# Four more tiles normalised during the fused Q-K product, and one ring of six row buffers in layer 1

### What is the reference?

```python
# layer 0
x = x + _layernorm(attn0(_layernorm(x)))     # softmax(tril(Q K^T)/32) over all 2048 keys; out = sum_k(A) * V
x = x + _layernorm(ffn0(_layernorm(x)))      # r * ((relu(xk W_k^T))^2 W_v^T), xr/xk mix each row with the row before
# layer 1
x = x + _layernorm(attn1(_layernorm(x)))     # 16 heads of 64, X + gelu(A) Wpost
x = x + _layernorm(ffn1(_layernorm(x)))      # silu(x Wg^T) * (x Wu^T), then Wd^T, hidden width 3072
```

### What does the change do?

It has two parts. While M is made, tiles 8 to 11 are prepared, one in every fourth of the 16 chunks, with the running estimate moved on by each chunk; `tile_step(T)` then prepares tile T + 12 in place of T + 8. And the two buffers `b_vs` for V rows of layer 1 join the four `b_t` buffers that keys, Q and K use: one ring of six, from the ninth taker on.

```diff
             else:
                 DVE.wait(t)
                 ev[b] = DVE.inc(v.tensor_copy(dst, src))
+            if n % 4 == 0:
+                prep(8 + n // 4)
             n += 1
+            B.tick(8 * U)
...
-        if T + 8 < 32:
-            prep(T + 8)
-        elif T < 26:
+        if T + 12 < 32:
+            prep(T + 12)
+        elif 24 <= T < 26:
             A2.prep1(0, 2 * (T - 24))
...
-        self.vs = [B.sb(f"b_vs{i}", D, BF16) for i in range(2)]
+        vs = [B.sb(f"b_vs{i}", D, BF16) for i in range(2)]
...
-        self.t2 = [B.sb(f"b_t{i}", D, BF16) for i in range(4)]
+        self.t2 = [B.sb(f"b_t{i}", D, BF16) for i in range(4)] + vs
...
     def t2_take(self):
-        k = self.t2_n % 4
+        n = self.t2_n
         self.t2_n += 1
+        k = n % 4 if n < 8 else (n - 8) % 6
         return k
...
-        vs = self.vs[T % 2]
-        B.ACT.wait(t, self.vs_free[T % 2])
+        k = self.t2_take()
+        vs = self.t2[k]
+        B.ACT.wait(t, *self.t2_free[k])
         ta = B.act(vs[:], bank, AF.Identity)
         self.pair_free[i] = [ta]
         B.SP.wait(ta)
-        self.vs_free[T % 2] = B.kvq_tok[(s, "v", i_)] = B.slot(f"dVs{T % 2}").dma(B.nc.sync.dma_start(
+        B.kvq_tok[(s, "v", i_)] = B.slot(f"dQs{k}").dma(B.nc.sync.dma_start(
...
+        self.t2_free[k] = [B.kvq_tok[(s, "v", i_)]]
```

More of the change, by code:

```diff
@@ L659, in __init__ @@
         self.w_tok = {}
-        self.t2_free = [[] for _ in range(4)]
+        self.t2_free = [[] for _ in range(6)]
         self.t2_n = 0
@@ L672, in __init__ @@
         self.th_free = None
-        self.vs_free = [None, None]
         self.x2_tok = {}
```

### What did one profiled run look like?

The page is one execution under the profiler, slowest core; times in us unless marked ns, Lnnn a source line. Parts: engine busy times, 40 slices in busy tenths (PEclk is TensorE's granted clock), DMA queues, the critical chain, the costliest instruction groups (busy, mean ns, idle before and its releaser), DMA issues.

```text
span 3360.0 us, 54664 instructions; the slowest of 8 cores (3318.4 to 3360.0 us)
## 1 busy us (share of the span) xinstructions
PE 3110.6 (93%) x19462; PEld 1222.3 (36%) x19462; DVE 1565.3 (47%) x2808; ACT 1853.1 (55%) x1948; POOL 667.9 (20%) x1157
## 2 busy tenths in 40 slices
PE   6899898999999988669999999999999999999998
PEld 2444443444444432223333333333333333333333
DVE  2456676655565534344344354354354344444431
ACT  2344433333333337776676776776776776776511
POOL 1244535322223220020030030030120120110301
PEclk9899998999999999889999999999999999999987
DMA  7244648344444431663344353354253344343332
GB/s 169 82 151 132 176 113 188 99 127 108 118 132 107 105 104 63 152 151 124 124 135 136 107 155 123 106 162 131 92 162 131 106 148 132 118 136 116 103 122 69
DMA packets 226906, 421.44 MB, mean 125 GB/s; under 512 B 84048, under 2 KB 108624, under 8 KB 225488
## 3 DMA queue, kind: packets, MB, share of 16 engines
q1 hardware_dynamic: 213936, 378.10, 35.5%
q0 software_dynamic: 12704, 39.85, 7.5%
HBM read 357.06 MB, written 104.86 MB: 137 GB/s over the span
## 4 chain that ended last, share of the span: by engine, by line
PE 73%; DVE 8%; ACT 7%; issue 5%; DMA 4%; POOL 2%; SPq 0%; DVEq 0%; POOLq 0%; ACTq 0%; another core or an unknown queue 0%
PE ps L1373 11%; PE ps L1385 11%; PE ps L763 9%; PE ps L1421 9%; PE ps L756 7%; PE p_t L1190 7%; PE ps L1172 6%; ACT c_pt L95 5%; PE p_n L1197 4%; PE ps L520 3%; PE ps L366 2%; PE ps L1316 2%; PE p_n L461 1%; DMA c_v<-s_v 1%; PE p_t L209 1%
## 5 line engine op out<-in xcount | busy, mean ns | idle before, releaser
L95 ACT ACTIVATE c_pt<-ps,negm 128x1024 bf16<-128x1024 f32 x1024 | 1075.3, 1114 | 224.0 <-PE ps L1174 222.9
L1172 PE MATMUL ps<-c_q,c_k 64*128 64x512 bf16 x1024 | 330.4, 386 | 95.8 <-ACT c_pt L95 80.7
L1373 PE MATMUL ps<-c_h,c_wg 128*128 128x512 bf16 x1536 | 375.8, 389 | 16.7 <-DMA c_h<-c_h 16.7
L1385 PE MATMUL ps<-c_h,c_wu 128*128 128x512 bf16 x1536 | 372.8, 387 | 0.0
L1421 PE MATMUL ps<-c_wd,c_hh 128*128 128x512 bf16 x1536 | 363.3, 391 | 5.5 <-DVE c_o L1322 3.2
L1174 PE MATMUL ps<-c_q,c_k 64*128 64x512 bf16 x1024 | 332.8, 388 | 0.0
L1190 PE MATMUL p_t<-c_pt,c_v 128*64 128x512 bf16 x2048 | 323.6, 396 | 1.4 <-DVE c_pvs L1208 1.1
L1379 DVE SCALAR_TENSOR_TENSOR c_th<-c_th,ps 128x512 f32<-128x512 f32 x192 | 132.0, 688 | 400.6 <-ACT c_th L95 400.6
L151 POOL TENSOR_SCALAR c_pof<-c_pof 128x1 f32<-128x1 f32 x32 | 6.6, 206 | 1377.5 <-DVE c_pof L144 1377.5
L95 ACT ACTIVATE c_th<-ps 128x512 f32<-128x512 f32 x192 | 114.7, 597 | 296.5 <-PE ps L1373 274.8
L1391 DVE TENSOR_TENSOR c_hh<-c_th,ps 128x512 bf16<-128x512 f32 x192 | 131.0, 682 | 217.5 <-PE ps L1385 215.9
(11 more groups left out here) (201 smaller groups left out, 4365.5 us busy)
## 6 DMA issues: line engine op xcount, KB each, us to landing
c_wg<-s_wg SPq DMA_DIRECT2D x192, 256.0 KB, 2.7
c_wu<-s_wu SPq DMA_DIRECT2D x192, 256.0 KB, 3.0
s_x<-r_xt SPq DMA_DIRECT2D x64, 512.0 KB, 3.8
c_k<-s_k SPq DMA_DIRECT2D x64, 512.0 KB, 4.8
c_v<-s_v SPq DMA_DIRECT2D x64, 512.0 KB, 5.9
r_xa<-x SPq DMA_DIRECT2D x32, 512.0 KB, 5.2
r_xt<-x SPq DMA_DIRECT2D x32, 512.0 KB, 4.1
r_xa<-s_x SPq DMA_DIRECT2D x32, 512.0 KB, 4.8
```

The costliest lines, as they stand in the source:

```text
L95: return self.ACT.inc(self.nc.scalar.activation(*a, **k))
L1172: nc.tensor.matmul(bank[:, 0:512], k_[0:64, tc * 128:(tc + 1) * 128], q_[0:64, :], start=True, stop=True, tile_position=(0, 0))
L1373: ins = nc.tensor.matmul(pA, self.wg[j][:, dc * 128:(dc + 1) * 128], self.h3[:, dc * TG:(dc + 1) * TG], start=(dc == 0), stop=(dc == DC - 1))
L1385: ins = nc.tensor.matmul(pB, self.wu[j][:, dc * 128:(dc + 1) * 128], self.h3[:, dc * TG:(dc + 1) * TG], start=(dc == 0), stop=(dc == DC - 1))
```

### How fast was the old version?

| what | value |
| --- | --- |
| time of the kernel, slowest core | 3344.2 us |
| the profiled execution, own time | 3361.03 us |
| its span | 3360.0 us |
| PE busy | 3110.6 us, 93% |
| ACT busy | 1853.1 us, 55% |
| DVE busy | 1565.3 us, 47% |
| POOL busy | 667.9 us, 20% |

### Faster or slower?

Change in run time: -0.37%.

The changed kernel takes 3329.7 us against 3344.2 us: a ratio of 0.9963, with a 95% interval of 0.9950 to 0.9976. It is 14.5 us faster, clear of the noise, and far inside 2%. Executions in which a whole die ran slow, some with a mean granted clock near 0.81 on its four cores, are left out of every time and count here.

What follows compares the result with a forecast made beforehand. TensorE was taken to set the time where the change acts first, waiting in order in the first tile steps. The terms 10 + 3 + 3 + 5 = 21 us gave 3323 us, with a range of 3304 to 3341 us.

Steps and rivals of the forecast that it cites:

- The 10.1 us of transpose waits between 60 and 240 us go almost wholly.: First tile steps: TensorE's transpose waits, 8.9 us for r_h and 1.2 us for statistics, go almost wholly: 10 us.
- 3 us of the lost clock come back there.: Between 100 and 200 us: about a third of the clock's loss of 10 us comes back, 3 us.
- 3 us more where the second sequence starts.: Around 350 to 420 us: four short steps lose their preparation, an estimated 3 us more.
- 5 us from the ring of six.: At layer 1's first V rows: with six buffers they wait for no store, up to 8 us, 5 counted.
- The steady groups and the third phase do not change.: Steady groups behind the first V rows wait for no store: nothing changes there, nor in the third phase.
- The feared slower side: V rows queue behind Q and K stores; eight groups stall 8 us each, 3408 us; slower by over 2%: 0.02.

Runs made afterwards that it cites:

- the lead given back: Against the kernel before: tiles 8 to 11 prepared while M is made, steps 0 to 3 prepare nothing, steps 4 to 23 tile T + 8, no ring; ratio 0.9979.
- four load buffers: The whole change plus a fourth buffer for the loads of x that feed the preparation (tiles 0 to 31); ratio 0.9955 to the kernel before.

### Why was the prediction right in its time, and wrong in most of its parts?

The forecast of 3323 us, no change beyond 2% and a little faster, was near the measured 3329.7 us; the sum behind it was 21 us for a measured 14.5 us. That it came so near is luck: of its four terms, 10, 3, 3 and 5 us, three measured nothing and one about three times its size, and some 5 us of the gain have no term. The main cause of the measured gain is this: every preparation of a tile that leaves a short tile step for the stretch in which M is made frees a little over 2 us on TensorE's path, and four left. With the tile part alone, all cores with an undisturbed clock ended 8.8 us earlier on average, and the second sequence's stretch, from its first to its last scores, fell from 195.6 to 187.1 us. With the preparations taken out of steps 0 to 3 instead of 20 to 23, they ended 9.0 us earlier. The M stretch is part of the cause: with the same lead bought by double preparations in steps 12 to 15, the second sequence started 8.6 us later and only 3.5 us of gain were left.

That accounts for about 9 of the 14.5 us. Where the other 5 or so come from stays open. One thing that moves the time of the slowest core is its clock: in 20 of the 25 further executions of the kernel before, two neighbouring cores ran part of the program at a granted clock of about 0.81, and these took 3356.5 us on average, the five others 3339.9 us. But the executions behind the 3344.2 us took 3342.3 to 3345.3 us, less than any with such a pair, so the pair does not explain them; the clocks of their cores are not on record. Without a pair, the changed kernel took 3332.6 us on average (11 executions), 7 us less than those five.

How often such a pair appeared changed with the kernel. It was there in 20 of 25 executions of the kernel before, in all 6 with the ring alone and in 4 of 5 with the lead given back: 30 of 36. With the longer lead, it appeared in 2 of 21 (whole change, tiles alone, four load buffers; 2 of 15 if only the chips of the first group are counted), and in 2 of 6 with the lead gained in steps 12 to 15. What the first group has in common, and the others have not, is TensorE's 4.1 us wait near 358 to 374 us; in two of the three profiled executions with slow pairs the low clock begins a few us behind that wait, on three pairs. In the third, the profile of the kernel before, it begins near 3205 us, a few us behind another wait, of 5.9 us, which the changed kernel has as well (6.0 us). Core 1 of the kernel before, a line of its timeline and two windows:

```profile
3196.74 3.39 PE L1373 MATMUL ps<-c_h,c_wg 128*128 128x512 bf16 x8 [5.92 <-DMA c_h<-c_h]
...
3202.00:3205.00 3.00, 3.00 (x16) 1.35 (x14) 1.24 (x2) 1.25 (x2) 0.00 (x0) 1.00 0.54 175
3205.00:3210.00 5.00, 5.00 (x21) 1.99 (x20) 1.69 (x4) 1.07 (x2) 2.35 (x1) 0.81 0.53 193
```

In each of these executions other cores have the same wait and no long low clock behind it. That the wait of 4.1 us brings the low clock on is thus made likely by counts and two traces, and is not shown.

The steps of the prediction, one by one:

- **"The 10.1 us of transpose waits between 60 and 240 us go almost wholly."** This step failed. They were 10.0 us in the kernel after, with the longer lead, and 9.9 us with a fourth load buffer as well. The reasoning was that the transpose is pulled forward ahead of its data because its tile started one step earlier. But a longer lead moves every tile, and each of the first steps still prepares one: the r_h of the tile that step 1 prepares is scaled late because ScalarE takes its work in program order and stands behind the scaling of a_vp (rows of V, scaled by their own norm), which waits for GpSimd. The Trainium skill, "TensorE: Matmul & The Clock Gate", section "Architectural detail: the array is 16× 32×32, not 1× 128×128", says that ScalarE and VectorE are strictly first in, first out; the trace agrees, with r_h's factors ready at 124.65 us and its scaling at 128.37 us in the kernel with a fourth load buffer. Only when steps 0 to 3 prepared nothing did the waits shrink, from 10 to 3.9 us, and then the second sequence started 10.2 us earlier.
- **"3 us of the lost clock come back there."** Nothing came back: 0.88 in both windows, as before, since the gaps that precede the dips stayed.
- **"3 us more where the second sequence starts."** The mechanism was right and the term too small: it measured 8.5 to 9.3 us. Two waits, together 5.3 us, went, and behind the longer one eight matmuls had taken 3.62 us in place of 1.89 us; the rest is preparation work out of steps that it lengthened. The prediction rests on the waits of 60 to 240 us; those of 240 to 500 us, 10.5 us for r_h in the kernel before, are not among its rows.
- **"5 us from the ring of six."** It measured nothing: +0.4 us with the ring alone. The V rows' stall was one face of a busy DMA stretch. The queue of SP was held 8.85 us by the issue of one load (8.58 us before), the next load took 8.40 us to land, and TensorE waited 10.8 us in place of 8.0 us.
- **"The steady groups and the third phase do not change."** This held: from the first to the last K product of layer 1 it is 749.9 us before, 751.9 us after, and 749.7 us in the second profile of the whole change. The feared slower side, V rows queuing behind Q and K in every group, was not seen.

One small thing was missed that cancels itself. M starts 2.5 us earlier with the preparations in its stretch (64.0 against 66.5 us), most likely because the issue of three loads of r_xt, at 53.38 us in the kernel before, then stands behind later work in the order of SP and no longer runs beside the last weight load, for which TensorE had waited 2.6 us. The four groups of transposes in the stretch (0.45 us each, start to start) and a wait of 1.7 us for instruction issue behind M, seen on the profiled core, use that up: the first scores start at 116.0 against 115.7 us.

### What carries over to other kernels?

When work is moved ahead "to hide it", count what stays in each step, not the lead: a longer lead alone removes no wait that the in-order engines make within the step, and the gain appears where steps end up with less work. Put the moved work where the other engines are idle, since the same work in fuller steps gave back 8.6 of 12.0 us here. Where a stall sits in a stretch with DMA near full, a buffer more for one of its victims may only choose the next victim, as here; and with eight cores look at all spans, because the slowest can tell of the clock rather than of the change.

### What did the runs show of the hardware?

- Besides full speed and the lower level, a third granted clock occurs: about 0.81 of full speed, for about 150 us, on two neighbouring cores while the other cores of the same die and moment read 1.00. In the window from 3200 to 3300 us of the kernel before, core 1 shows 0.82 and core 2 shows 1.00:

```profile
3200.00:3300.00 100.00, 98.99 (x382) 40.78 (x381) 33.01 (x48) 15.46 (x25) 2.35 (x1) 0.82 0.40 127
...
3200.00:3300.00 100.00, 98.75 (x449) 42.37 (x447) 30.40 (x47) 16.58 (x26) 6.69 (x8) 1.00 0.34 111
```

  The Trainium skill, "TensorE: Matmul & The Clock Gate", section "Seeing it yourself", describes a peak-current limiter that takes a whole die to 13/16 of the clock (0.8125) once three of its cores run dense matmuls. The level agrees with these rows (0.79 to 0.83). The extent does not: here two of four cores stayed at it, and in most executions of the changed kernel none of the eight did, though the profiled core multiplies for 93% of its span. In the profiled executions all four cores of a die were at it only for short spells, in that of the changed kernel, where cores 4 to 7 read 0.81 to 0.85 from 330 to 335 us and cores 0 and 3 read 1.00. Core 6, then core 0:

```profile
330.00:335.00 5.00, 5.00 (x27) 2.37 (x25) 1.52 (x3) 3.36 (x4) 2.43 (x8) 0.81 0.93 227
...
330.00:335.00 5.00, 4.10 (x25) 1.92 (x23) 1.65 (x2) 3.75 (x6) 2.71 (x6) 1.00 0.93 187
```

  The measurement decides: where a profile shows a long stay it came to a pair, or in one execution to a pair on each die; in 9 of the 30 executions with such a pair both pairs of one die were low by their mean clocks.
- Executions of the kernel before with such a pair took 17 us more on average than those without (3356.5 against 3339.9 us), more than the whole change was worth, and how often it appeared differed with the schedule: 30 of 36 executions of the kernels whose TensorE waits 4.1 us near 358 to 374 us, 2 of 21 of those whose longer lead comes from the M stretch. What sets it off was not settled.
- In the stretch from 540 to 600 us of the kernel before, loads from SP of 512 KB took a median of 11.9 us to land (r_xt), against 6.0 us for the same kind of load over the whole run, while GpSimd's weight loads used 44.3% of the 16 engines and the loads and stores of SP 40.0%.
